# Sums over the states of a selective scan, issued to four 64x64 parts of TensorE's array

### What does this kernel compute?

```python
def step(h, inp):                       # layer 0; layer 1 does the same twice, once with time reversed
    dt_t, B_t, C_t, u_t = inp
    dA = jnp.exp(dt_t[:, :, None] * A)
    h = h * dA + (dt_t * u_t)[:, :, None] * B_t[:, None, :]
    y = jnp.einsum('bdn,bn->bd', h, C_t)          # the sum over the 16 states
    return (h, y)
...
y = jnp.transpose(ys, (1, 0, 2)) + u * D_param
y = y * jax.nn.silu(z)
return jnp.einsum('bsd,ed->bse', y, out_proj_w)
```

### Which lines change?

A matmul of `add_state` that went through the whole 128x128 array becomes two that each use a 64x64 part. Block q of 128 channels is split in halves; `QUARTERS` gives the four matmuls of a slot: half `bank` of block q (rows `SIDES[bank]`) goes to PSUM bank `bank`, on the partitions of side `bank ^ q`. So each of the two banks now holds one half of each block, and for half of the channels the half has changed places. The matmuls with the diagonal matrix go the same way. The forward result that is added at the second state lies in the swapped order already, and its matmul is as before. The host lays the weights and bias of the gate's projection and the rows of the output weights out in that order, so the gate and the output projection run unchanged.

```diff
@@ -139,6 +139,8 @@
         GROUPS += turn_groups(_k + 1)
 G = {key: n for n, key in enumerate(GROUPS)}
 TAKER = ["dve" if key[0] == "out" else "scan" if key[0] == "ahead" else "act" for key in GROUPS]
+SIDES = [slice(0, P // 2), slice(P // 2, P)]
+QUARTERS = [(q, bank, SIDES[bank ^ q], SIDES[bank]) for q in range(2) for bank in range(2)]
 AHEAD = {HALVES * (k - 1) + (SILU0 if c.layer == 0 else SILU1) + 1: k for k, c in enumerate(WORK) if k and k in GATED}
 
 
@@ -1564,17 +1566,18 @@
                     pe.wait_ge(y_free, 2 * k + p)
                     if p == 0:
                         pe.wait_ge(diag_ready, sum(t <= k for t in TURNS))
-                    for q in range(2):
+                    for q, bank, side, rows_of in QUARTERS:
                         e = 2 * p + q
-                        pe.matmul(psum[:, q, :], diag_d[:, e, :], u_now[:, e, :], start=True, stop=False, skip_group_check=True)
+                        pe.matmul(psum[side, bank, :], diag_d[rows_of, e, rows_of], u_now[rows_of, e, :],
+                                  start=True, stop=False, skip_group_check=True)
                 if n == 1 and c.layer and c.backward:
                     for q in range(2):
                         e = 2 * p + q
                         pe.matmul(psum[:, q, :], ident[:, :], y_forward[c.at][:, e, :], start=False, stop=False, skip_group_check=True)
                 pe.wait_ge(weighed, at + 1)
-                for q in range(2):
-                    last = pe.matmul(psum[:, q, :], ident[:, :], hbuf[:, at % RING, q, :], start=False, stop=n == NS - 1,
-                                     skip_group_check=True)
+                for q, bank, side, rows_of in QUARTERS:
+                    last = pe.matmul(psum[side, bank, :], ident[rows_of, rows_of], hbuf[rows_of, at % RING, q, :],
+                                     start=False, stop=n == NS - 1, skip_group_check=True)
                 last.then_inc(summed, 1)
 
             pe.wait_ge(sct_ready, 1)
@@ -2211,6 +2214,11 @@
 
         return kmajor(w.T)
 
+    def as_summed(v):
+
+        v = v.reshape(KE // 2, 2, 2, P // 2, -1)
+        return np.stack([np.stack([v[:, side ^ bank, bank] for side in range(2)], 1) for bank in range(2)], 1).reshape(DI, -1)
+
     def chans(v):
 
         v = v.reshape(v.shape[0], -1)
@@ -2228,7 +2236,7 @@
 
     put(C_CONVW, g0("conv_w")), put(C_CONVB, g0("conv_b")), put(C_DTB, g0("dt_proj_b"))
     put(C_D, g0("D_param")), put(C_A, g0("A_log"))
-    put(C_BX, g1("bx")), put(C_BZ, g1("bz"))
+    put(C_BX, as_summed(g1("bx"))), put(C_BZ, g1("bz"))
     for d in range(2):
         put(C_BC + d * KE, g1(f"bc{d + 1}")), put(C_BDT + d * KE, g1(f"bdt{d + 1}"))
         put(C_D1 + d * KE, g1(f"Dp{d + 1}")), put(C_A1 + d * KE * NS, g1(f"Alog{d + 1}"))
@@ -2240,9 +2248,10 @@
     rows = np.concatenate([g1("norm1_g"), g1("norm1_b"), g1("bf"), g2("bq"), g2("bv"), g2("film_out_b"), g3("v_b"), g3("out_b")])[None]
     ada_w = np.concatenate([g0("ada_w").T, g1("Wada").T, g2("film_emb_W"), g3("emb_w")], 1)
     ada_b = np.concatenate([g0("ada_b"), g1("bada"), g2("film_emb_b"), g3("emb_b")])[None]
-    w0 = np.concatenate([kmajor(g0("in_proj_w").T), xproj(g0("x_proj_w")), kmajor(g0("out_proj_w").T)], 1)
-    w1 = np.concatenate([kmajor(g1("Wx").T), kmajor(g1("Wz")), kmajor(g1("Wc1").T), kmajor(g1("Wc2").T),
-                         xproj(g1("Wdbc1")), xproj(g1("Wdbc2")), kmajor(g1("Wf").T)], 1)
+    in_proj = np.concatenate([g0("in_proj_w")[:DI], as_summed(g0("in_proj_w")[DI:])], 0)
+    w0 = np.concatenate([kmajor(in_proj.T), xproj(g0("x_proj_w")), kmajor(as_summed(g0("out_proj_w").T))], 1)
+    w1 = np.concatenate([kmajor(as_summed(g1("Wx")).T), kmajor(g1("Wz")), kmajor(g1("Wc1").T), kmajor(g1("Wc2").T),
+                         xproj(g1("Wdbc1")), xproj(g1("Wdbc2")), kmajor(as_summed(g1("Wf").T))], 1)
     wdt = np.stack([g0("dt_proj_w").T, g1("Wdt1").T, g1("Wdt2").T], 1)
     w23 = np.stack([np.concatenate([kmajor(w) for w in (g2("Wq"), g2("Wk"), g2("Wv"), g2("film_out_W"))], 1),
                     np.concatenate([kmajor(w) for w in (g3("q_w"), g3("k_w"), g3("v_w"), g3("out_w"))], 1)], 1)
```

### What does the profiler show before the change?

How to read it: one execution, slowest core, us unless ns; L and a number is a source line. 1 busy time by engine, 2 the same in 40 slices (tenths; PEclk the granted TensorE clock), 3 DMA queues, 4 the chain that set the end, 5 groups by cost and what they waited for, 6 DMA issues and landing times.

```text
span 2235.9 us, 19266 instructions
## 1 busy us (share of the span) xinstructions
PE 1934.1 (86%) x6016; PEld 773.0 (35%) x6016; DVE 1862.0 (83%) x2189; ACT 1194.1 (53%) x2143; POOL 1150.4 (51%) x584
## 2 busy tenths in 40 slices
PE   6688998989898889888888888899799779999986
PEld 2223433324343333333333333243563323333323
DVE  2667989899999999999999999998667488888813
ACT  2536455455556555544655555554451356666672
POOL 2466868778878777678788777776000000000000
PEclk9699999989999999989999999999996789999998
DMA  5141212122222222222222222322031053330001
GB/s 188 40 135 63 70 63 72 57 72 66 76 67 72 75 72 75 73 61 71 72 71 73 76 71 76 96 73 79 11 92 24 11 107 42 42 36 2 2 1 38
DMA packets 80714, 143.20 MB, mean 64 GB/s; under 512 B 14587, under 2 KB 19643, under 8 KB 80076
## 3 DMA queue, kind: packets, MB, share of 16 engines
q1 hardware_dynamic: 80612, 141.98, 22.7%
HBM read 132.34 MB, written 9.01 MB: 63 GB/s over the span
## 4 chain that ended last, share of the span: by engine, by line
PE 54%; DVE 23%; POOL 8%; ACT 6%; issue 6%; DMA 2%; SPq 1%; POOLq 0%; DVEq 0%; ACTq 0%
PE psum L1576 17%; DVE hbuf L2136 10%; PE psum L680 6%; POOL hbuf L1324 5%; PE psum L1411 5%; PE psum L666 4%; DVE hbuf L2121 4%; DVE gain L956 4%; PE psum L646 4%; PE psum L561 3%; PE psum L1556 2%; PE psum L1569 2%; PE psum L1438 2%; PE psum L1387 2%; PE psum L550 2%
## 5 line engine op out<-in xcount | busy, mean ns | idle before, releaser
L1324 POOL TENSOR_TENSOR hbuf<-hbuf,cbuf 128x1024 f32<-128x1024 f32 x384 | 902.3, 2357 | 364.2 <-DVE hbuf L2136 179.7
L1576 PE MATMUL psum<-hbuf,ident 128*128 128x512 f32 x1536 | 791.2, 639 | 147.3 <-POOL hbuf L1324 147.1
L1928 ACT ACTIVATE psum<-slots,cols 128x512 f32<-128x512 f32 x768 | 524.2, 687 | 411.8 <-DVE hbuf L2136 409.1
L2121 DVE TENSOR_TENSOR hbuf<-slots,psum 128x1024 f32<-128x1024 f32 x384 | 460.0, 1198 | 50.9 <-PE psum L1556 48.7
L2136 DVE TENSOR_TENSOR_SCAN hbuf<-psum,hlast,hbuf 128x512 f32<-128x512 f32 x384 | 470.1, 1265 | 21.8 <-ACT psum L1928 21.8
L2136 DVE TENSOR_TENSOR_SCAN hbuf<-psum,hbuf 128x512 f32<-128x512 f32 x384 | 447.1, 1204 | 12.1 <-ACT psum L1928 11.8
L1576 PEld LDWEIGHTS psum<-hbuf,ident 128*128 128x128 f32 x1536 | 273.4, 196 | 464.3 <-issue 276.6
L956 DVE TENSOR_REDUCE gain<-psum 128x1 f32<-128x512 f32 x512 | 314.4, 680 | 74.4 <-PE psum L646 74.2
L646 PE MATMUL psum<-slots 99*128 99x512 bf16 x512 | 212.6, 419 | 25.2 <-DVE gain L968 13.1
L511 POOL COPY wl<-hbuf 128x512 f32<-128x512 f32 x8 | 4.9, 616 | 443.0 <-PE psum L680 414.4
L666 PE MATMUL psum<-slots 102*128 102x512 bf16 x512 | 194.8, 388 | 6.4 <-ACT xn_flat L837 1.7
(11 more groups left out here) (261 smaller groups left out, 1949.7 us busy)
## 6 DMA issues: line engine op xcount, KB each, us to landing
cbuf<-scr_c SPq DMA_DIRECT2D x384, 256.0 KB, 3.1
slots<-scr_qk SPq DMA_DIRECT2D x96, 128.0 KB
scr_qk<-slots SPq DMA_DIRECT2D x10, 512.0 KB, 2.8
wl<-in_w SPq DMA_DIRECT2D x1, 3968.0 KB, 12.3
wl<-in_ada_w SPq DMA_DIRECT2D x1, 3584.0 KB
xt<-in_x SPq DMA_DIRECT2D x2, 1024.0 KB, 12.4
wl<-in_w SPq DMA_DIRECT2D x2, 1024.0 KB, 6.1
out<-xt SPq DMA_DIRECT2D x2, 1024.0 KB, 4.8
```

The source lines that it names most:

```text
L1324: pool.tensor_tensor(hs, hs, cbuf[:, at % CRING:at % CRING + 1, :].to_broadcast([P, 2, TC]), ALU.mult).then_inc(weighed, 1)
L1576: last = pe.matmul(psum[:, q, :], ident[:, :], hbuf[:, at % RING, q, :], start=False, stop=n == NS - 1, skip_group_check=True)
L1928: act.activation(decay_bank(at, q), dts[k % 2][:, e, :], ACT.Exp, scale=coefficient(WORK[k], e, n)).then_inc(decay, 1)
L2121: dve.tensor_tensor(hbuf[:, at % RING, :, :], ws[k % 2][:, 2 * p:2 * p + 2, :], psum[:, 2 + at % 2:3 + at % 2, :].to_broadcast([P, 2, TC]) ...
```

### How long did it take before?

| what | before |
|---|---|
| median of 3 runs | 2242.05 us (2237.53 to 2243.84) |
| the profiled execution's own time | 2237.73 us |
| its span in the trace | 2235.9 us |
| TensorE matmul (PE) busy | 1934.1 us, 86% |
| VectorE (DVE) busy | 1862.0 us, 83% |
| ScalarE (ACT) busy | 1194.1 us, 53% |
| GpSimd (POOL) busy | 1150.4 us, 51% |
| granted TensorE clock, mean | 0.939 |

### Did it help?

Change in run time: -3.2%.

| what | before | after |
|---|---|---|
| median | 2241.26 us (2237.53 to 2243.84, now 4 runs) | 2169.89 us (2168.83 to 2170.33, 4 runs) |
| ratio | | 0.9679, 95% interval 0.9663 to 0.9694: faster |
| profiled execution, its span | 2237.73 us, 2235.9 us | 2168.83 us, 2166.9 us |
| PE, DVE busy over the span | 1934.1 us, 1862.0 us | 1744.4 us, 1857.6 us |
| granted TensorE clock, mean | 0.939 | 0.842 |

What follows compares the result with a forecast made beforehand. VectorE was taken to set the scans' pace, its some 98 us of idle time bounding the gain. Of 58 us of waits for TensorE, 45 were taken as regained: 2242 - 45 = 2197 us, range 2165 to 2245.

Steps and rivals of the forecast that it cites:

- What can be regained is VectorE's idle time, however much TensorE gains: In the scans, VectorE sets the pace, busy 1375.88 of 1474 us; the change can give back its idle time, some 98 us.
- Eight passes on four parts take two rounds, about 1.05 us: A slot's sum on four array parts takes two rounds instead of four, about 1.05 us with the tail, against 1.98 us.
- TensorE saves some 350 us: Over 384 sums in the scans, 0.93 us less a slot saves some 350 us of TensorE's time, nearly all off the path.
- Of 58 us of VectorE's waits for TensorE, 45 are regained: Waits for B's spread (48.7 us) and last sums (9.2): some stay; 45 us regained, including a little from earlier projections.
- 33.6 us are waits for ScalarE, which the change does not touch directly: Of VectorE's idle time in the scans, 33.6 us wait for ScalarE; the change does not touch those directly.
- 2197 us: Forecast time of the whole kernel, 2242 - 45 us; range 2165 to 2245 us, chance of faster 0.73.
- The strongest way to slower: Parts sharing rows or columns run in turn, about 2730 us, or tiling changes drain the array; chance of slower 0.14.
- The middle case: Sums in the scans get half of the overlap and a pause: time near 2260 us; slower overall had chance 0.14.
- A pause of 1.25 us: Seen before the attention's 16 passes on four column parts; cited for a drain at tiling changes around each sum.

### Why was the prediction right, and what it missed?

The main cause: a sum (the matmuls that add one state of two channel blocks into the accumulator) fell from 1.98 to 1.09 us, since the four 64x64 parts work side by side. What stands behind the sums in TensorE's queue goes earlier, and VectorE, which was busy 1376 of the scans' 1474 us, loses 66 us of idle time there (98 to 32 us). The kernel went from 2241.26 to 2169.89 us.

- *What can be regained is VectorE's idle time, however much TensorE gains.* Right. TensorE's busy time in the scans fell by 193 us and the time by 71. With the sums cut to a sixteenth of their length TensorE lost 214 us more, and the time only 6 (2163.98 us). One part of the reason does not hold: the prediction had VectorE setting the pace, and TensorE's gain nearly all off the path, already before the change. There the chain that ended last was 54% TensorE's and 23% VectorE's, and with two parts instead of four TensorE was busy 18.6 us longer and the kernel 18 us slower. TensorE held the pace, and VectorE was the next limit close behind; the gain ends at VectorE all the same.
- *Eight passes on four parts take two rounds, about 1.05 us.* Right: 1.09 us at the higher clock. That it is the side-by-side work, not the cutting, shows in two runs. The same number of small matmuls on only two parts takes four rounds, 1.93 us, and the kernel 2259.95 us. With half of the sums left out on the full array, and no parts, a sum takes 1.13 us and the kernel 2178.94 us.
- *TensorE saves some 350 us.* Too much: the sums' busy time fell from 791.2 to 524.4 us, 0.69 us a sum and not 0.93, since the clock granted in the scans fell from 0.96 to 0.82. It cost little: TensorE's time is mostly off the path by then.
- *Of 58 us of VectorE's waits for TensorE, 45 are regained.* This was a little high: the waits for the spread of B (the matmul that VectorE's next multiply needs) went from 48.7 to 21.8 us, and those of the gate's product for the last sums from 9.2 to 0.9, together 35. What stayed lies in the first chunks; from 630 us to the end of the scans all of VectorE's waits together are 2.2 us, where they were 42.9.
- *33.6 us are waits for ScalarE, which the change does not touch directly.* This is the term that was mis-sized: the sum put it at nothing, and 27.6 us of it went, to 6.0. ScalarE waited for TensorE in its turn. For 10.0 of the 33.6 us it was the sums themselves: ScalarE copies the finished accumulator before its next decays, stood up to 3.4 us before that copy, and the scan behind it waited some 2.5 us, four times. All its waits for this copy went from 16.5 to 2.9 us. In others it copies what TensorE projects behind the sums; it stood 2.68 us before one such copy, and the scan waited 0.90 us. Two waits in the first chunks, 8.0 us together before and 3.9 after, follow no such wait of ScalarE, and their cause stays open. With half of the sums left out, and nothing on ScalarE changed, VectorE's wait for ScalarE fell to 12.1 us. With this term the sum comes to 35.2 + 27.6 + 3.7 of small waits = 66.5 us, and VectorE's busy time was 3.5 us lower: the 70 us between the two stretches of the scans.
- *2197 us.* The two sizes erred in opposite ways, 10 us too much for TensorE and 28 too little for ScalarE. The measured time is 27 us below the forecast and 5 us above the lower end of the range; the mechanism was right, but the size was not.
- *The strongest way to slower: parts that don't run side by side, or a pause at each change of tiling.* The first did not happen. The middle case, half of the overlap and a pause, was put near 2260 us without a working; with two parts instead of four, which is half of the overlap, the kernel took 2259.95 us. Of the pause there is a small piece: on two parts, where the side-by-side work only makes up for the cutting, TensorE was busy 18.6 us longer (0.05 us a sum) and the kernel 18 us slower. A pause of 1.25 us, as one stood in the attention, did not follow the sums: the spread behind one started 1.03 us after the sum did. The Trainium skill, "TensorEngine Tiling (Array Packing)", section "Key Properties", says that tiles work independently and that a change of the tiling mode drains TensorE. The trace agrees with the first part by the 1.09 us. For the second, the two-part run shows the weights of a projection loaded when its matmuls are due and no longer during the sum, and 3.79 us from a sum's start to the spread behind the projection against 3.64 us; that a drain is the reason is not shown.

### What carries over to other kernels?

When an engine is made faster and a second one is nearly full, the gain is the second one's idle time that hangs on the first (here 193 us of TensorE's busy time brought 71 us). That includes waits booked on a third engine: follow that engine's own waits one step back before leaving them out of the sum. A matmul with an identity or another block-diagonal matrix wastes half of the array; cut into four 64x64 parts with rows and columns all used, it took about half of the time here (1.09 us instead of 1.98), if two blocks are there to fill the parts and the consumers can live with the swapped halves. Cutting into two parts alone gave nothing and cost 18 us, where full-array matmuls follow the small ones.

### What did the runs show of the hardware?

- Float32 matmuls issued to four 64x64 parts, two passes each, took 1.09 us for eight passes, against 1.98 us for four passes of the full array: the passes of one part did not stand in the way of the next part.
- Before, the weights of a full-array matmul behind a sum were loaded while the sum ran; behind a sum on two 64x64 parts they were loaded when the matmul was due, and the two steps together took 3.79 us instead of 3.64.
- TensorE's mean granted clock in the scans was 0.96 before (busy 1307.65 of 1474 us), 0.82 after (1114.77 of 1404) and 0.68 with the sums cut to 32 tokens (900.95 of 1404). In single stretches it is one of its two levels, 0.50 or 1.00. The eight passes of the diagonal matmuls took 1.98 us at 0.50, after TensorE had stood idle for 3.13 and 2.88 us; a sum a little later, also eight passes, took 1.09 us at 1.00. The matmuls, and the two stretches in the columns of the earlier trace rows:

```profile
926.17 0.61 PE L1558 MATMUL psum<-bcs,pick 48*128 48x512 bf16 x1 [3.13 <-DVE hbuf L2124]
929.66 1.98 PE L1571 MATMUL psum<-slots,wl 64*64 64x512 f32 x8 [2.88 <-DVE slots L2147]
...
935.30 1.09 PE L1579 MATMUL psum<-hbuf,ident 64*64 64x512 f32 x8
```
```profile
930.00:932.00 2.00, 2.00 (x12) 0.49 (x8) 2.00 (x3) 0.96 (x3) 1.00 (x1) 0.50 0.00 1
934.00:936.00 2.00, 2.00 (x12) 0.51 (x10) 2.00 (x3) 1.33 (x4) 1.60 (x1) 1.00 0.00 0
```

By the Trainium skill, "TensorE: Matmul & The Clock Gate", section "Part 1: The HAM clock gate", the clock gate has two states, 1.2 and 2.4 GHz. The two durations, one not quite twice the other, agree.
